# Linear-attention states as fp32 column tiles, q, v and routing weights moved earlier and by DMA, token-major halves of q and k, new instruction orders

**Profiler page.** One profiled execution on the slowest core, in us unless ns is written; L12 is line 12 of the kernel. 1 busy time (PEld: TensorE's weight loads), 2 busy tenths in 40 slices (PEclk: granted clock), 3 DMA queues, 4 the chain that ended last, 5 costly groups with the idle time before them and its releaser, 6 DMA issues.

```text
span 62.6 us, 1564 instructions; the slowest of 8 cores (60.6 to 62.6 us)
## 1 busy us (share of the span) xinstructions
PE 52.9 (84%) x575; PEld 37.9 (61%) x575; DVE 48.9 (78%) x142; ACT 37.6 (60%) x93; POOL 42.1 (67%) x46
## 2 busy tenths in 40 slices
PE   4975779994399999569999999999749999999920
PEld 4954554361146475167677686576538789999910
DVE  2949967968969999997989999999099888538620
ACT  2510256949999999999143948987417675930000
POOL 6927974999689999999896690066880785391000
PEclk9999965799999999999999999999999999999999
DMA  0658899970121100000093999994000000000041
GB/s 0 169 105 128 257 283 290 373 295 17 24 35 23 24 0 0 0 5 21 0 166 64 148 237 211 226 188 98 22 0 0 0 10 0 0 0 0 0 126 42
DMA packets 4374, 5.62 MB, mean 90 GB/s; under 512 B 1408, under 2 KB 2560, under 8 KB 4368
## 3 DMA queue, kind: packets, MB, share of 16 engines
q1 hardware_dynamic: 4224, 5.43, 37.2%
q10 hardware_dynamic: 144, 0.10, 0.8%
HBM read 5.09 MB, written 0.29 MB: 86 GB/s over the span
## 4 chain that ended last, share of the span: by engine, by line
DMA 40%; PE 22%; ACT 19%; SPq 7%; issue 5%; DVE 2%; DVEq 0%
DMA rw_spread<-rw_rows 22%; DMA stage<-w_in 15%; ACT y_tmp L576 7%; PE out_ps L1349 7%; PE g_ps L1335 4%; SPq L338 3%; PE g_ps L1359 3%; DMA rw_rows<-rw_t 3%; SPq L321 2%; ACT elu_e L514 2%; PE g_ps L1328 2%; ACT elu_r L518 2%; ACT acc_s L576 2%; SPq L316 1%; PE g_ps L1289 1%
## 5 line engine op out<-in xcount | busy, mean ns | idle before, releaser
L396 POOL TENSOR_TENSOR acc_s<-acc_s,y_tmp 128x384 f32<-128x384 f32 x13 | 13.4, 1029 | 6.4 <-ACT y_tmp L576 6.0
L1110 PE MATMUL y_ps<-w_hi,xt_hi 128*128 128x384 f16 x32 | 10.6, 330 | 2.0 <-ACT acc_s L576 1.7
L576 ACT ACTIVATE y_tmp<-y_ps,rw 128x192 f32<-128x192 f32 x26 | 9.6, 438 | 3.6 <-PE y_ps L1112 3.5
L1112 PE MATMUL y_ps<-w_hi,xt_lo 128*128 128x384 f16 x32 | 10.4, 326 | 0.0
L1111 PE MATMUL y_ps<-w_lo,xt_hi 128*128 128x384 f16 x32 | 10.4, 326 | 0.0
L421 POOL TENSOR_TENSOR mixed_lo<-mixed,mixed_hi 128x512 f16<-128x512 f32 x6 | 6.9, 1159 | 4.1 <-ACT mixed_hi L598 4.1
L894 DVE SCALAR_TENSOR_TENSOR acc_v<-y_ps,rw,acc_v 128x192 f32<-128x192 f32 x22 | 8.0, 407 | 0.2 <-PE y_ps L1112 0.2
L940 DVE TENSOR_TENSOR mixed<-rw_spread,g_ps 128x512 f32<-128x512 f32 (+1 forms) x10 | 5.4, 575 | 2.3 <-DMA rw_spread<-rw_rows 1.6
L386 POOL TENSOR_TENSOR w_lo<-stage,w_hi 128x768 f16<-128x768 f32 x4 | 6.4, 1638 | 1.0 <-ACT w_hi L498 1.0
L1110 PEld LDWEIGHTS y_ps<-w_hi,xt_hi 128*128 128x128 f16 x32 | 3.1, 97 | 6.3 <-ACT acc_s L576 2.4
L1122 PE MATMUL y_ps<-warm_bf 128*32 128x128 bf16 x48 | 4.9, 283 | 0.9 <-POOL warm_bf L353 0.9
(11 more groups left out here) (180 smaller groups left out, 147.2 us busy)
## 6 DMA issues: line engine op xcount, KB each, us to landing
rw_spread<-rw_rows SPq DMA_DIRECT2D x4, 512.0 KB, 10.6
stage<-w_in SPq DMA_DIRECT2D x4, 384.0 KB, 8.1
out_pack<-out_pack_in SPq DMA_DIRECT2D x1, 776.0 KB, 11.0
x<-x_in SPq DMA_DIRECT2D x2, 128.0 KB, 3.1
lin_pack<-lin_pack_in SPq DMA_DIRECT2D x1, 256.0 KB, 6.0
out<-out_sb SPq DMA_DIRECT2D x1, 192.0 KB, 2.0
v_blocks<-v_ones SPq DMA_DIRECT2D x8, 18.0 KB, 1.9
gate_pack<-gate_pack_in ACTq DMA_DIRECT2D x1, 99.0 KB, 3.1
```

Of the source, the lines that this page charges most:

```text
L396: g.tensor_tensor(acc_s[:, i, :, :], acc_s[:, i, :, :], y_tmp[:, count % TMP, :, :], ALU.add)\
L576: a_.activation(dst, bank[:, u * W3:(u + 1) * W3], ACT.Copy, scale=rw[:, i, 2 * p + u:2 * p + u + 1]).then_inc(y_read["S"], 1)
L1110: t_.matmul(dst, lh, rh, start=True, stop=False)
L1112: last = t_.matmul(dst, ll, rh, start=False, stop=True)
```

**Old kernel.**

- runs: 63.99 and 64.57 us, median 64.28
- profiled execution, its own time: 64.47 us
- its span, slowest core (core 4): 62.6 us
- spans of all cores: 60.6 to 62.6 us
- mean granted TensorE clock, by core: 0.972 to 1.000
- busy: TensorE / VectorE / ScalarE / GpSimd: 52.9 / 48.9 / 37.6 / 42.1 us

**Reference program.**

```
s += k_i v_i^T ;  z += k_i ;  value_i = (q_i s) / (q_i z + 1e-6)     # per head
A = values Wo + bo
```

```
q, k, v = sum_e rw[t, e] * (xn[t] @ {q,k,v}_proj[e])                 # width 64 each
attn    = softmax(causal(q k^T / 8)) v
F[t]    = sum_e rw[t, e] * (attn[t] @ o_proj[e])
```

**Patch.**

**Linear states.** GW = 36 columns is one head group of v with its ones. `tile_states`, `chunk_states`, `v_high`, `v_low`, `k_tokens_low` and the two kinds of carry go. `states(n)` makes 15 states (slot c: everything in its tile before chunk c, or for c a multiple of 4 the whole tile before) directly in fp32, each as four matmuls of 32 output rows by 36 columns. Two masks of 8 and 7 slots replace five; GpSimd chains the tiles' states (`chain_carry` twice) and adds them to the inner slots (`add_carries`). `la_before` is 16 column-tile matmuls per tile (12 for tile 0).

**DMA alone.** q_groups is now [group, token] and filled by four DMAs; v goes to an HBM tensor and comes back by four DMAs into v_blocks. `group_q` and `spread_v` go. Of four `place_k` ScalarE makes three, VectorE one (before, two and two).

**q and k.** `qk_high` (ScalarE) and `qk_low` (GpSimd) halve the token-major q and k, `qk_transpose` is four half-precision matmuls into one bank, with an identity or one scaled by -1/8, and `keep_qk` (ScalarE) copies all three results out at once. Tiles 0 to 2 use bank b_ps for the transposes and the scores, tile 3 uses y_ps[2]. `attn_ps` of tile 3 is y_ps[0], `wo_ps` is y_ps[1].

**Sums.** For tiles 0 to 2 GpSimd adds acc_v to acc_s (`y_join`, 384 columns), and `y_finish` adds its two halves; tile 3 keeps one sum on each engine. READER of tile 3 becomes VSVSVSSV.

**Orders.** SyncE: v_rows out, q_groups x4, rw_rows out, v_blocks x4, rw_spread x4. TensorE: project(2) ahead of y(0,0); weights_transpose after y(0,0); k_to_tokens after y(0,3); states(0), states(1) after y(0,5); linear_scores(0), (1) after y(1,4), (2) after y(1,6), (3) and la_before(0) after y(1,7); qk_transpose(0) after y(2,5); soft_scores(0) after y(3,1); probs_transpose(0), qk_transpose(1) after y(3,4). After y(3,7): soft_scores(1), attend(0), la_within(0), la_before(1), la_within(1), qk_transpose(2), la_before(2), probs_transpose(1), soft_scores(2), la_within(2), la_before(3), la_within(3), attend(1), qk_transpose(3), add_pairs(0,0), soft_scores(3), probs_transpose(2), add_pairs(0,1), val_transpose, attend(2), probs_transpose(3), project_values, add_pairs(1,0), (1,1), attend(3), add_pairs(2,*), (3,*). GpSimd, ScalarE and VectorE are as in the diff.

```diff
@@ sync
             sp.wait_ge(v_ready, 1)
-            sp.wait_ge(v_set, 2)
-            for s in range(S4 // 2):
-                for j in range(CT):
-                    sp.dma_start(v_blocks[C * s:C * s + C, :, j, s, :, :], v_ones[C * j:C * j + C, :, s, :, :])\
-                      .then_inc(v_moved, 16)
+            sp.dma_start(v_rows.rearrange("(i p) s w -> p i (s w)", p=P),
+                         v_ones[:, :, :, :, :].rearrange("p i s g m -> p i (s g m)")).then_inc(v_rows_stored, 16)
+
+            sp.wait_ge(q_ready, 1)
+            sp.wait_ge(groups_set, 1)
+            for n in range(G):
+                rows = slice(C * n, C * n + C)
+                sp.dma_start(q_groups[rows, n, :], q_t[rows, :]).then_inc(q_grouped, 16)
 
             sp.wait_ge(rw_t_ready, 1)
             sp.dma_start(rw_rows, rw_t[:, :]).then_inc(rw_rows_stored, 16)
+
+            sp.wait_ge(v_rows_stored, 16)
+            sp.wait_ge(v_set, 2)
+            by_row = v_rows.rearrange("(c t) s w -> s t c w", t=C)
+            for s in range(S4):
+                sp.dma_start(v_blocks[C * s:C * s + C, :, :, s, :, :].rearrange("p i j g m -> p (i j) (g m)"),
+                             by_row[s]).then_inc(v_moved, 16)
+
             sp.wait_ge(rw_rows_stored, 16)
@@ gpsimd
+            def y_join(i):
...
+                g.tensor_tensor(acc_s[:, i, :, :], acc_s[:, i, :, :], acc_v[:, i, :, :], ALU.add).then_inc(y_joined, 1)
+            def qk_low(i):
...
+                g.tensor_tensor(qk_parts[:, i, 1, :, :].rearrange("p n d -> p (n d)"),
+                                qkv[:, i, 0:2, :, :].rearrange("p n u d -> p (n u d)")[:, HD:],
+                                qk_parts[:, i, 0, :, :].rearrange("p n d -> p (n d)"), ALU.subtract)\
+                 .then_inc(qk_lo_ready, 1)
+            def add_carries():
...
+                g.tensor_tensor(past_state[:, 1:NT, 1:CT, :], past_state[:, 1:NT, 1:CT, :],
+                                past_state[:, 1:NT, 0, :].unsqueeze(2).broadcast_to([P, NT - 1, CT - 1, GW]), ALU.add)\
+                 .then_inc(carry_ready, 1)
             w3_low(2)
+            y_add(0, 0)
             w3_low(3)
-            y_add(0, 0)
             y_add(0, 1)
-            v_low()
-            residual()
             y_add(0, 2)
             y_add(0, 3)
-            add_carry(1)
+            y_join(0)
             y_add(1, 0)
-            y_sum_s(0)
+            eo_low()
             y_add(1, 1)
+            chain_carry(2)
             y_add(1, 2)
-            y_sum_s(1)
-            eo_low()
-            add_carry(2)
+            chain_carry(3)
+            y_join(1)
+            qk_low(0)
+            add_carries()
             y_add(2, 0)
+            qk_low(1)
             y_add(2, 1)
             y_add(2, 2)
-            y_sum_s(2)
+            y_join(2)
             y_add(3, 0)
+            qk_low(2)
             y_add(3, 1)
             y_add(3, 2)
-            y_sum_s(3)
+            last_sum_s()
             mixed_low(0, 0)
+            qk_low(3)
             mixed_low(0, 1)
+            residual()
@@ scalar
             w3_high(2)
-            w3_high(3)
             elu_exp(0)
             elu_relu(0)
             elu_exp(1)
+            elu_relu(1)
             y_scale(0, 1)
+            keep_weights()
             y_scale(0, 2)
...
+            k_tokens()
+            w3_high(3)
+            place_k(0)
             y_scale(0, 4)
@@ vector
+            values()
             y_add(0, 0)
...
             elu(0)
             elu(1)
+            place_k(3)
+            y_add(0, 3)
...
             row_max(1)
...
             mix(0, 0)
             mix(0, 1)
...
             la_guard(0)
+            la_inverse(0)
+            y_add(3, 7)
+            last_sum_v()
+            y_finish(3)
@@ tensor
+            def states(n):
+
+                first, last_slot = (1, 2 * CT + 1) if n == 0 else (2 * CT + 1, NC)
+                if n == 0:
+                    pe.wait_ge(v_ready, 1)
+                    pe.wait_ge(k_tok_ready, 1)
+                    pe.wait_ge(rw_t_ready, 1)
+                slots = sorted(range(first, last_slot), key=lambda c: (c % CT or CT, c))
+                for c in slots:
+                    i, rows = (c // CT, c % CT * C) if c % CT else (c // CT - 1, P)
+                    at = (c - first) * GW
+                    for k in range(G):
+                        cols = slice(C * k, C * k + C)
+                        last = t_.matmul(state_ps[n][cols, at:at + GW], k_tok[0:rows, i, cols],
+                                         v_ones[0:rows, i, :, k, :], start=True, stop=True)
+                last.then_inc(states_ready, 1)
@@ la_before
+                for n in range(G):
+                    for j in range(0 if i else 1, CT):
+                        tokens = slice((i * CT + j) * C, (i * CT + j + 1) * C)
+                        t_.matmul(o[C * j:C * j + C, n * GW:(n + 1) * GW], q_groups[:, n, tokens],
+                                  past_state[:, i, j, :], start=(n == 0), stop=False, skip_group_check=True)
```

More of the change, by code:

```diff
@@ L128, in build @@
         k_places = sb("k_places", [P, NC, S4, C])
[L129 to L133, removed]
+        q_groups = sb("q_groups", [P, G, T])
+        k_tok = sb("k_tok", [P, NT, D])
         v_ones = sb("v_ones", [P, NT, S4, G, M1])
@@ L896, in y_add, with last_sum_v @@
                          .then_inc(y_read["V"], 1)
-            def y_sum_v(i):
-                dve.wait_ge(y_read["V"], 2 * sum(r.count("V") for r in READER[:i + 1]))
-                v.tensor_tensor(sum_v[:, i, :], acc_v[:, i, 0, :], acc_v[:, i, 1, :], ALU.add)\
-                 .then_inc(sum_v_ready, 1)
+            def last_sum_v():
+                dve.wait_ge(y_read["V"], 2 * sum(r.count("V") for r in READER))
+                v.tensor_tensor(last_v[:, :], acc_v[:, NT - 1, 0, :], acc_v[:, NT - 1, 1, :], ALU.add)\
+                 .then_inc(last_v_ready, 1)
@@ L917, in k_low_part @@
-            def k_low_part(i):
-                dve.wait_ge(k_high_ready, i + 1)
-                v.scalar_tensor_tensor(out=tile(k_low, i), in0=banks(i)[1][:, 0:P], scalar=-SCALE, in1=tile(k_high, i),
-                                       op0=ALU.mult, op1=ALU.subtract).then_inc(qk_low_ready, 1)
+                if i == NT - 1:
+                    dve.wait_ge(last_s_ready, 1)
+                    dve.wait_ge(last_v_ready, 1)
+                    one, other = last_v[:, :], last_s[:, :]
+                else:
+                    dve.wait_ge(y_joined, i + 1)
+                    one, other = acc_s[:, i, 0, :], acc_s[:, i, 1, :]
@@ L922, in row_max @@
+                one, other = (t.rearrange("p (n d) -> p n d", d=HD).unsqueeze(2).broadcast_to([P, 3, 2, HD])
+                              for t in (one, other))
+                v.tensor_tensor(qkv[:, i, :, :, :], one, other, ALU.add).then_inc(qkv_ready, 1)
             def row_max(i):
                 dve.wait_ge(s_ready, i + 1)
-                v.tensor_reduce(neg_max[:, i:i + 1], banks(i)[2][:, 0:(i + 1) * P], AX.X, ALU.min)\
+                v.tensor_reduce(neg_max[:, i:i + 1], qk_ps(i)[:, 0:(i + 1) * P], AX.X, ALU.min)\
@@ L1202, in linear_scores @@
                 for j in range(CT):
-                    c = i * CT + j
-                    last = t_.matmul(tile(score_ps[i], j), k_places[:, c, :, :].rearrange("p s t -> p (s t)"),
-                                     q_groups[:, c, :, :].rearrange("p g t -> p (g t)"), start=True, stop=True)
+                    tokens = slice((i * CT + j) * C, (i * CT + j + 1) * C)
+                    last = t_.matmul(tile(score_ps[i], j),
+                                     k_places[:, i * CT + j, :, :].rearrange("p s t -> p (s t)"),
+                                     q_groups[:, :, tokens], start=True, stop=True)
@@ L1376, in _ @@
             project(1)
+            project(2)
             y(0, 0)
[L1378 removed]
+            weights_transpose()
             y(0, 1)
@@ L1381, in _ @@
             y(0, 3)
+            k_to_tokens()
             y(0, 4)
             y(0, 5)
+            states(0)
+            states(1)
             y(0, 6)
@@ L1386, in _ @@
             y(1, 0)
-            k_to_tokens()
             y(1, 1)
@@ L1422, in _ @@
             y(3, 4)
-            soft_scores(1)
-            k_transpose(2)
-            q_transpose(2)
             probs_transpose(0)
+            qk_transpose(1)
             y(3, 5)
             y(3, 6)
+            y(3, 7)
+            soft_scores(1)
             attend(0)
-            y(3, 7)
-            soft_scores(2)
-            la_before(0)
             la_within(0)
```

423 lines of the change are left out of this document (162 added, 261 removed).

**Outcome.** Run time went down by 6.3%.

The changed kernel takes 61.33 us (median of 11 runs, 60.17 to 61.70), the kernel before 64.57 beside it (10 runs). The ratio, from which disturbed runs are left out, is 0.9372 with a 95% interval of 0.9316 to 0.9427: on the 64.28 us of the start that is 60.24 us, and the forecast was 60.2. In the seven runs above 61.2 us the slowest of the eight cores ended at 59.5 us or later, in the others at 58.8 or earlier, while the median core stayed between 58.0 and 58.3 in all but one.

What follows compares the result with a forecast made beforehand. TensorE was taken as full in both windows, VectorE nearly in the first: y(1,0) at 20.8 + 17.1 work + 0.9 idle = 38.8; + 15.9 + 1.0 = 55.7; + 2.7 = 58.4 span; + 1.87 = 60.3, forecast 60.2 us, range 58.2 to 62.9.

Steps and rivals of the forecast that it cites:

- states, 60 matmuls: Early stage on TensorE, before y(0,6): states(0) and states(1) as fp32 column tiles take 1.6 us.
- y(1,0) starts: End of the early stage: y(1,0) starts at 20.8 us against 19.04 before, a loss of 1.8 us.
- its idle time: TensorE from y(1,0) to y(3,7): 0.9 us idle taken, where the window before had 1.3.
- rw_spread landed (36.7 plus the 3 us taken): DMA queue: rw_spread lands at 36.7, plus 3 us for v_blocks' small HBM packets, about when needed (39.5).
- y_finish(3) then ends near 42.8: VectorE after y(3,7): acc_v ready at 42.1, y_finish(3) ends near 42.8, before 48.2 in the old trace.
- the lock of the earlier trace rows: Early stage: a VectorE instruction with two SBUF inputs waits for the running GpSimd one, then needs 0.55 us.
- TensorE is full: Both windows around y(3,7): work taken from TensorE counts in full, as long as VectorE and GpSimd can follow.
- Rival 1: Middle window: GpSimd sets the pace, joins come late, y_finish(3) at 44.8, TensorE two us idle; 62.2 us, chance 0.13.
- 1.0 for idle: TensorE's tail behind y(3,7): 1.0 us idle beside 15.9 of work, including 0.3 of wait for qk_transpose(3).
- Rival 2: Tail: transposes, keep, scores, maximum, exponential of tiles 1 to 3 share one bank; four 0.6 us stalls, 62.6 us; chance 0.14.
- Rival 3: v_blocks' small HBM packets delay rw_spread; slower than before above 73 ns a packet, 66.2 us at 88 ns; chance 0.06.
- Rival 4: Early stage on TensorE: column tiles run one after another, 7.2 us of states, 65.8 us; chance 0.03.

Runs made afterwards that it cites:

- qk_first: The changed kernel with GpSimd's qk_low(3) ahead of mixed_low(0,0) instead of behind it: 60.43 us, ratio 0.9376; timed again 60.48 us, ratio 0.9341.

**Why the prediction was right, and which steps missed.**

| step | predicted | measured (core 1) |
| --- | --- | --- |
| states, 60 matmuls | 1.6 us | 1.86 us |
| y(1,0) starts | 20.8 | 21.48 (20.7 to 21.1 on five other cores) |
| TensorE busy, middle window | 17.1 | 17.10 |
| its idle time | 0.9 | 0.3 |
| y(3,7) done | 38.8 | 38.9 |
| la_before(0) | 0.3 | 0.39 |
| GpSimd's last sum ends | 42.3 | 42.89 |
| y_finish(3) ends | 42.8 | 44.4 |
| tail of TensorE, work and idle | 15.9 + 1.0 | 15.74 + 1.48 |
| end of TensorE's work | 55.7 | 56.12 |
| from there to the end of the span | 2.7 | 2.4 |
| rw_spread landed (36.7 plus the 3 us taken) | 39.7 | 37 at the latest |
| VectorE, busy time over the span | some 8 less | 48.9 to 40.9 |
| GpSimd, busy time over the span | 2.8 more | 42.1 to 43.6 |
| span, time | 58.4, 60.2 | 58.5, 60.41 profiled, 60.24 by the ratio |

The sum of TensorE's work was right, and so was the bound as far as this change went. Some steps missed, and the total of 60.2 owes its closeness in part to luck: errors of 0.3 to 0.7 us in single terms cancel.

- **The step "y_finish(3) then ends near 42.8"** failed, by 1.6 us. The last sum ended 0.6 late, since ScalarE had the fourth high half of the weights ready at 18.6 and not at 18.1 and GpSimd's w3_low(3) ended at 20.4 and not at 19.75. The other 1.0 us is a stretched instruction. The prediction used the lock of the earlier trace rows for the elus, not here, where two SBUF inputs of VectorE meet the first mixed_low of GpSimd:

```profile
42.92 1.49 DVE L913 TENSOR_TENSOR qkv<-last_v,last_s 128x384 f32<-128x384 f32 x1 [0.49 <-POOL last_s L416]
```

  In qk_first, with that mixed_low behind it, the same instruction took 0.56. The Trainium skill (SBUF — State Buffer, section "Who interferes with whom") says that a VectorE instruction with two SBUF inputs contends with a GpSimd instruction that reads SBUF. The traces agree: 1.49 us beside mixed_low, 0.56 without. The price was small only because la_within(3), its stop and attend(1) stood in front of TensorE's wait; in qk_first, where the stretch is gone, the two stops there are only 0.2 to 0.3 us shorter.
- **"TensorE is full", so its work counts in full.** It held for the change (GpSimd ends the middle just when TensorE does), but not beyond: 3.9 us less gave 0.6 in the best run and nothing in the median, 3.9 more cost 2.4 to 2.8. Rival 1 (GpSimd sets the pace) was in that sense true for the last sum, and it had y_finish(3) at 44.8, near the 44.4 measured; its price of two microseconds did not come, since TensorE's two stops there are 1.4 us together.
- **The term "1.0 for idle" in the tail** was 1.48. Of it 1.42 are the two stops ahead of qk_transpose(3), for which the prediction had 0.3; their sum is set by the late low halves, so this is the first miss once more.
- **What cancelled.** The later start of y(1,0) (0.7 on this core) and the smaller idle time in the middle (0.3 for 0.9); the longer tail (0.3) and the shorter end of the span (0.3).

Rival 2 (a line of waits in one bank) did not come. Rival 3 needed 73 ns a packet; the traces have 17 to 18. Rival 4 needed 7.2 us of states, and they take 1.86. That is 31 ns a matmul with the end of the last one in it, and 29 from start to start in the first 32, where the prediction took 25 from the earlier trace rows and rounded up.

**What to carry to other kernels.**

Once two or three engines are equally full, taking work from one gives little: weigh every cut against the next engine's queue. A wait on the path of some cores only is worth less than its length; look at all cores before it is priced. And add up the stops ahead of one instruction on every core: if the sum is the same everywhere, the last wait sets it, and shortening a stop in front of it gives nothing. The same view over all cores keeps a difference between two cores from being taken for one between two kernels.

**What was not expected of the hardware.**

- A stop of 0.5 to 1.1 us in a burst of small matmuls, at the same place of the program on every core, and moved by 24 records when 24 matmuls ahead were taken away or added.
- A granted clock of 0.50 (1.2 GHz) for some 3 us behind a stretch in which TensorE was busy for 1.7 to 2.1 of 3 us, on one core and not on its neighbours with the same program and pauses as long; two matmuls of 512 columns then took 1.06 us in place of 0.60.
- 17 to 18 ns for a packet of 144 B out of HBM, against 14 ns from SBUF to SBUF.
